# GCN target tiles 19 to 23 summed from gathered edge rows instead of dense adjacency blocks

## What was changed

The sums of tiles 19 to 23 in the GCN are made from gathered rows. Group 9 (tiles 18 and 19) sums tile 18 densely in matmuls of 125 columns and tile 19 from gathered rows; groups 10 and 11 are wholly gathered. The lists have 10, 10, 10, 10 and 9 blocks of 128 edges, so 49 gathers; each tile adds one product for its own rows. The order of the groups becomes 0, 1, 2, 10, 3, 4, 5, 11, 6, 9, 7, 8, 12. The GRU stores its output rows to a new DRAM tensor `t_pairs_s`. GpSimd waits for these stores, issues ten gathers, and then for each of the first 13 tiles one gather between the two `deviation` calls and two behind. The gathers of `t_z0` move from tiles 5 to 17 to tiles 13 to 24, one between and one behind. The store and the reload of the adjacency columns are gone, and with them the diagonal additions for tiles 19 to 23. The diff, without two one-line changes of an index:

```diff
@@ -158,6 +158,8 @@
               for i in (*range(sum(MEAN_GAPS[:n]), sum(MEAN_GAPS[:n + 1])), MEAN_FAR + n)]
 GRU_GROUPS = (0, 1, 2, 7, 3, 8, 4, 9, 5, 10, 6, 11, 12)
 GRU_ORDER = [t for g in GRU_GROUPS for t in range(2 * g, min(2 * g + 2, TILES))]
+GCN_GROUPS = (0, 1, 2, 10, 3, 4, 5, 11, 6, 9, 7, 8, 12)
+GCN_ORDER = [t for g in GCN_GROUPS for t in range(2 * g, min(2 * g + 2, TILES))]
 HOT_ORDER = [*range(MEAN_FAR, TILES), *range(FAR, MEAN_FAR)]
 Visit = namedtuple("Visit", "stage tile turn start stop")
 
@@ -166,7 +168,8 @@
 
 
     out = []
-    for stage, order, tiles in ((0, MEAN_ORDER, range(MEAN_FAR, TILES)), (1, GRU_ORDER, range(FAR, TILES - 1))):
+    for stage, order, tiles in ((0, MEAN_ORDER, range(MEAN_FAR, TILES)), (1, GRU_ORDER, range(FAR, TILES - 1)),
+                                (2, GCN_ORDER, range(HOT_AT, TILES - 1))):
         for turn, tile in enumerate(order):
             if tile in tiles:
                 start = out[-1].stop if out else 0
@@ -182,7 +185,7 @@
         if visit.stage == stage:
             for n in range(visit.start, visit.stop):
                 free = [s for s, until in enumerate(spots) if until >= visit.turn]
-                spot = min(free, key=lambda s: (last[s], s))
+                spot = min(free, key=lambda s: (stage == 2 and visit.turn < 18 <= spots[s], last[s], s))
                 out[n] = spot, last[spot]
                 last[spot] = n
     return out
@@ -193,13 +196,16 @@
 TURN_OF = {t: n for n, t in enumerate(MEAN_ORDER)}
 LATE_PAIRS = sorted(((min(TURN_OF[2 * m], TURN_OF[2 * m + 1]), m) for m in range(PAIRS - 1)), reverse=True)[:7]
 SPOTS = ([TILES] * 10 + [until for until, _ in LATE_PAIRS for _ in range(2)],
-         [TILES] * 9 + list(range(TILES - 1, 5, -1)))
+         [TILES] * 9 + list(range(TILES - 1, 5, -1)),
+         [TILES] * 5 + [15] * 17 + list(range(TILES - 1, 9, -1)))
 HOME = {n: home for stage, spots in enumerate(SPOTS) for n, home in housing(stage, spots).items()}
 LAST_OF = [max(TURN_OF[t] for t in range(2 * m, min(2 * m + 2, TILES))) for m in range(PAIRS)]
 BACK1_STEPS = [(m, b) for m in range(PAIRS - 1, -1, -1) for b in range(2)]
 BACK2_STEPS = [(m, b) for m in sorted(range(PAIRS), key=lambda m: LAST_OF[m]) for b in range(2)]
 BURST = 5
 GRU_PACE = (20,) + (5,) * (TILES - 1)
+GCN_PACE = 10, 1, 2
+FAR_Z = (0, 1, 2, 3, 20, 16, 17, 18, 19, 24, *range(4, 16), 21, 22, 23)
 DH = FEAT // HEADS
 KC = FEAT // 128
 ZW = FEAT + 2 * HEADS
@@ -615,8 +621,7 @@
     junk = k.junk[:, 0:13 * P]
     whh8 = k.whh[:, :, :].rearrange("f c n -> f (c n)").bitcast(F8)
     hots = [k.adj_all[:, n % TILES, PITCH * (HOT_AT + n // TILES):PITCH * (HOT_AT + n // TILES) + P] for n in range(GATHERS)]
-    hot_columns = k.adj[:, :, PITCH * HOT_AT:PITCH * (TILES - 1)].bitcast(U32)
-    COLUMN_TURNS = (8, 11, 14, 17, 20)
+    own_hot = k.adj[:, GATHERS % TILES, PITCH * (HOT_AT + GATHERS // TILES):PITCH * (HOT_AT + GATHERS // TILES) + P]
     rings = [[whh8[:, 2048 + 1024 * n:2048 + 1024 * (n + 1)].bitcast(F16) for n in range(4)]
              + [k.work[:, 8 * FEAT + FEAT * n:8 * FEAT + FEAT * (n + 1)].bitcast(F16) for n in range(3)]
              + [k.W1[:, n, :].bitcast(F16) for n in range(KC)]
@@ -626,6 +631,10 @@
                                      k.far_rows[:, :, :].rearrange("p k s -> p (k s)"))]
     rings.append(idle + [k.big[:, 8 * 1024 + 1024 * n:8 * 1024 + 1024 * (n + 1)].bitcast(F16) for n in range(4)]
                  + [k.pairB_all[:, GRU_ORDER[t], :] for t in SPOTS[1][9:]])
+    rings.append(idle + [w[:, :, :].rearrange("f c n -> f (c n)")[:, FEAT * n:FEAT * (n + 1)].bitcast(F16)
+                         for w, many in ((k.wih, 6), (k.whh, 5)) for n in range(many)]
+                 + [k.work[:, FEAT * n:FEAT * (n + 1)].bitcast(F16) for n in range(6)]
+                 + [k.pairA_all[:, GCN_ORDER[t], :] for t in SPOTS[2][22:]])
 
     def gathered(n):
 
@@ -654,7 +663,7 @@
     far_in = [nc.alloc_semaphore(name=f"far_in{n}") for n in range(3)]
     B = sems("back2_", "acc copied product read bias x var rstd nmr h hi lo")
     xh_in, stored = k.sems("back2_xh_in"), k.sems("stored")
-    G = sems("gru_", "columns acc copied turned turned_out product rz read gates pre new x var rstd nmr h hi lo diagonal")
+    G = sems("gru_", "acc copied turned turned_out product rz read gates pre new x var rstd nmr h hi lo diagonal")
     hold_in = [k.sem(f"gru_hold{n}") for n in range(len(hold))]
     x_in = k.sems("cell_x_in")
     C = sems("gcn_", "acc copied product read var rstd x var2 rstd2 nmr2 h turned turned_out product_z z")
@@ -754,10 +763,11 @@
             for a, b in ((0, 112), (112, P)):
                 sp.dma_start(d["pairs"][P * i + a:P * i + b, :], k.pairA[a:b, i, :]).then_inc(M["stored"], 16)
 
-        def store_columns(n):
-
-            part = slice(TILES // len(COLUMN_TURNS) * n, TILES // len(COLUMN_TURNS) * (n + 1))
-            sp.dma_start(d["columns"][:, part, :], hot_columns[:, part, :]).then_inc(G["columns"], 16)
+        def store_s(i):
+            sp.wait_ge(G["lo"], i + 1)
+            tile = GRU_ORDER[i]
+            for a, b in ((0, 112), (112, P)):
+                sp.dma_start(d["pairs_s"][P * tile + a:P * tile + b, :], k.pairB[a:b, tile, :]).then_inc(M["stored"], 16)
 
         def load_xh(p):
             if p == 0:
@@ -793,9 +803,9 @@
 
         def load_x2(i):
             sp.wait_ge(*((C["x"], i - 1) if i >= 2 else (G["x"], TILES)))
-            n = GRU_ORDER.index(i)
+            n = GRU_ORDER.index(GCN_ORDER[i])
             sp.wait_ge(stored[n % 2], turns(n, 1) + 16 * (n // 2 + 1))
-            sp.dma_start(k.xin_all[:, FEAT * (i % 2):FEAT * (i % 2 + 1)], d["x2p"][i, :, :]).then_inc(x_in[i % 2], 16)
+            sp.dma_start(k.xin_all[:, FEAT * (i % 2):FEAT * (i % 2 + 1)], d["x2p"][GCN_ORDER[i], :, :]).then_inc(x_in[i % 2], 16)
 
         sp.wait_ge(built["padded"], 65)
         sp.wait_ge(built["evicted"], len(BLOCKS))
@@ -816,8 +826,6 @@
                 load_weight(i - 3)
             if i >= 6:
                 store_g(i - 6)
-            if i in COLUMN_TURNS:
-                store_columns(COLUMN_TURNS.index(i))
             if i == 22:
                 sp.wait_ge(W["prepared"], 1)
                 sp.dma_start(names.bitcast(I32), d["src_rows"][0:TILES, :]).then_inc(indexed, 16)
@@ -853,6 +861,8 @@
         for i in range(TILES):
             sp.wait_ge(G["x"], i + 1)
             sp.dma_start(d["x2p"][GRU_ORDER[i], :, :], x2_tile[i % 2]).then_inc(stored[i % 2], 16)
+            if i >= 1:
+                store_s(i - 1)
             if i + 2 < TILES:
                 load_x1(i + 2)
             if i + len(hold) < TILES:
@@ -860,6 +870,7 @@
 
         load_x2(0)
         load_x2(1)
+        store_s(TILES - 1)
         for i in range(TILES):
             if i == 0:
                 sp.wait_ge(indexed, 64)
@@ -891,7 +902,8 @@
                 pool.wait_ge(S[rstd], per * (i + 1))
                 g.tensor_tensor(st[:, 10:11], st[:, 7:8], st[:, 9:10], ALU.mult).then_inc(S[nmr], 1)
 
-        g.iota(k.number[:, :], pattern=[[1, 32]], base=0, channel_multiplier=0, allow_small_or_imprecise_dtypes=True)
+        for p, n in enumerate(GCN_GROUPS):
+            g.iota(k.number[:, 2 * p:2 * p + 2], pattern=[[1, 2]], base=2 * n, channel_multiplier=0, allow_small_or_imprecise_dtypes=True)
         g.iota(k.index[:, :], pattern=[[0, 1]], base=0, channel_multiplier=1, allow_small_or_imprecise_dtypes=True)
         pool.wait_ge(D["plus_one"], 1)
         g.tensor_tensor(k.dinv[:, 0:TILES], k.dinv[:, 0:TILES], k.mhalf[:, 0:TILES], ALU.pow).then_inc(D["root"], 1)
@@ -905,7 +917,7 @@
         def gather(q, n, s):
 
             wait_past(pool, F["used"], max(HOME[n][1] + 1, VISITS[q - 3].stop if q >= 3 else 0))
-            g.indirect_dma_start(gathered(n), None, d["pairs"], bass.IndirectOffsetOnAxis(ap=k.far_src[:, s:s + 1], axis=0)
+            g.indirect_dma_start(gathered(n), None, d["pairs_s" if VISITS[q].stage == 2 else "pairs"], bass.IndirectOffsetOnAxis(ap=k.far_src[:, s:s + 1], axis=0)
                                  ).then_inc(landed(q)[0], 16)
 
         def rest(q, n, s):
@@ -930,16 +942,35 @@
                 before = one
             deviation(i, k.st[i % 2], G, "var", "rstd", "nmr", k.dinvu[:, GRU_ORDER[i]:GRU_ORDER[i] + 1])
 
+        def far_row(n):
+            for t in FAR_Z[n:n + 1]:
+                g.indirect_dma_start(far_z(t), None, d["z0"][:, :], bass.IndirectOffsetOnAxis(ap=idx[:, 1, t:t + 1], axis=0)
+                                     ).then_inc(T["far"], 16)
+
+        pool.wait_ge(M["stored"], 3 * 32 * TILES)
+        waiting = gathers(2)
+        for one in itertools.islice(waiting, GCN_PACE[0]):
+            gather(*one)
         for i in range(TILES):
-            deviation(i, k.st[i % 2], C, "var", "rstd")
-            deviation(i, k.st2[i % 2], C, "var2", "rstd2", "nmr2")
-            if i == 5:
+            if i == 13:
                 pool.wait_ge(T["hot"], 1)
                 pool.wait_ge(T["base"], 16)
```

(93 more changed lines are left out.)

## The computation

```python
h = jnp.maximum(_layernorm(x, axis=-1), 0.0)
x = x + _L2_gnn_ref(h, edge_index, W, b, gamma, beta)
...
def gcn_conv(x, edge_index, W, b):
    n = x.shape[0]
    loops = jnp.arange(n, dtype=edge_index.dtype)
    src = jnp.concatenate([edge_index[0], loops])
    dst = jnp.concatenate([edge_index[1], loops])
    deg = jax.ops.segment_sum(jnp.ones_like(dst, dtype=x.dtype), dst, num_segments=n)
    dinv = jnp.where(deg > 0, jax.lax.rsqrt(deg), 0.0)
    norm = dinv[src] * dinv[dst]
    h = x @ W.T
    msgs = norm[:, None] * h[src]
    out = jax.ops.segment_sum(msgs, dst, num_segments=n)
    return out + b
...
h = gcn_conv(x, edge_index, W, b)
h = layer_norm(h, gamma, beta)
h = jax.nn.relu(h)
```

## Where the time went without the edit

| what | value |
|---|---|
| median of three runs | 1222.6 us |
| time of the profiled execution | 1221.65 us, its span 1219.7 us |
| mean granted TensorE clock | 0.979 of full speed |
| PE busy | 1120.4 us (92%) |
| DVE busy | 663.2 us (54%) |
| ACT busy | 402.4 us (33%) |
| POOL busy | 366.2 us (30%) |
| chain that ended last | PE 83%, DVE 7%, POOL 4%, issue 3% |
| DMA | 119.55 MB, mean 98 GB/s |

### One profiled run, no edit

How to read it: one execution, slowest core, us unless ns; L and a number is a source line. 1 busy time by engine, 2 the same in 40 slices (tenths; PEclk the granted TensorE clock), 3 DMA queues, 4 the chain that set the end, 5 groups by cost and what they waited for, 6 DMA issues and landing times.

```text
span 1219.7 us, 22386 instructions
## 1 busy us (share of the span) xinstructions
PE 1120.4 (92%) x8799; PEld 872.3 (72%) x8799; DVE 663.2 (54%) x1938; ACT 402.4 (33%) x860; POOL 366.2 (30%) x550
## 2 busy tenths in 40 slices
PE   1699999999999996999999999999999998999980
PEld 1566666678887883566888888666767677898970
DVE  7977456783444653622354543264446565555566
ACT  3756554437655510122121121122222221221124
POOL 7830010011000006544011112665566111456210
PEclk9999999999999998999999999999999999999995
DMA  4210010006798623433455443342333221122003
GB/s 158 91 49 18 19 26 19 14 10 173 189 200 194 147 82 108 149 98 104 164 167 181 156 146 109 97 118 85 102 116 118 80 80 42 51 61 59 26 11 107
DMA packets 114247, 119.55 MB, mean 98 GB/s; under 512 B 55016, under 2 KB 92771, under 8 KB 114126
## 3 DMA queue, kind: packets, MB, share of 16 engines
q1 hardware_dynamic: 94844, 77.59, 22.8%
q0 software_dynamic: 12032, 27.45, 7.9%
q10 hardware_dynamic: 7262, 13.04, 3.1%
HBM read 65.31 MB, written 35.50 MB: 83 GB/s over the span
## 4 chain that ended last, share of the span: by engine, by line
PE 83%; DVE 7%; POOL 4%; issue 3%; ACT 1%; DMA 1%; SPq 0%; DVEq 0%; ACTq 0%; POOLq 0%
PE ps L595 22%; PE ps L554 15%; PE ps L2200 11%; PE ps L982 8%; PE ps L2224 4%; PE ps L953 3%; PE ps L1086 3%; PE ps L1088 3%; PE ps L1010 2%; PE ps L1112 2%; PE ps L1092 2%; PE ps L1090 2%; POOL pairA L1902 2%; PE ps L995 1%; PE ps L1136 1%
## 5 line engine op out<-in xcount | busy, mean ns | idle before, releaser
L595 PE MATMUL ps<-big,pairB 128*128 128x250 fp8e4 (+1 forms) x2600 | 287.4, 268 | 3.0 <-issue 2.7
L595 PEld LDWEIGHTS ps<-big,pairB 128*128 128x128 f16 x2600 | 247.1, 98 | 34.2 <-issue 3.7
L2200 PE MATMUL ps<-pairA,adj 125*125 125x512 f16 x625 | 206.1, 403 | 0.0
L886 POOL TENSOR_TENSOR st<-st,mhalf 125x1 f32<-125x1 f32 x100 | 62.8, 628 | 333.5 <-DVE st L1561 332.2
L554 PE MATMUL ps<-adj,pairB 125*128 125x250 fp8e4 (+1 forms) x1300 | 146.2, 267 | 1.2 <-DVE pairB L1623 1.2
L554 PEld LDWEIGHTS ps<-adj,pairB 125*128 125x128 f16 x1300 | 123.3, 99 | 15.6 <-DVE pairB L1623 1.5
L2137 ACT ACTIVATE adj<-ps 125x450 fp8e4<-125x450 f32 (+6 forms) x191 | 97.3, 518 | 99.6 <-PE ps L2226 99.0
L2226 PEld LDWEIGHTS ps<-wih 128*128 128x128 bf16 x615 | 84.5, 144 | 51.4 <-issue 0.3
L982 PE MATMUL ps<-pairA,adj 125*125 125x512 f16 x450 | 103.1, 386 | 10.2 <-issue 9.7
L2226 PE MATMUL ps<-wih 128*128 128x7 bf16 (+5 forms) x615 | 101.6, 178 | 0.0
L982 PEld LDWEIGHTS ps<-pairA,adj 125*125 125x125 fp8e4 x450 | 62.3, 139 | 49.4 <-issue 15.5
(11 more groups left out here) (338 smaller groups left out, 1817.5 us busy)
## 6 DMA issues: line engine op xcount, KB each, us to landing
t_adjTp<-big SPq DMA_DIRECT2D x25, 416.0 KB, 3.8
big<-t_adjTp ACTq DMA_DIRECT2D x25, 416.0 KB, 4.4
pairB<-xin SPq DMA_DIRECT2D x98, 64.0 KB, 2.0
t_pairs<-pairA SPq DMA_DIRECT2D x50, 112.0 KB
t_xh<-work SPq DMA_DIRECT2D x13, 256.0 KB
pairB<-in_x SPq DMA_DIRECT2D x5, 640.0 KB, 10.1
t_h0p<-pairB SPq DMA_DIRECT2D x5, 640.0 KB, 2.9
work<-t_xh SPq DMA_DIRECT2D x25, 128.0 KB
```

Of the source, the lines that this page charges most:

```text
L595: last = pe.matmul(out, half_pair(k, m, b)[:, FEAT * part + 128 * c:FEAT * part + 128 * (c + 1)], slots[:, s:s + n, m, 0:P, b], start=star ...
L886: g.tensor_tensor(st[:, 9:10], st[:, 8:9], k.mhalf[:, 0:1], ALU.pow).then_inc(S[rstd], 1)
L2200: last = pe.matmul(k.ps[0:P, 6 + t % 2, :], k.adj[:, j, PITCH * i:PITCH * i + P], k.pairA[:, j, :], start=(j == 0), stop=(j == TILES - 1))
```

## Timing with the edit

Slower: a run takes 0.76% more time than it did.

Ten runs of the changed kernel took 1228.72 to 1233.67 us, median 1231.19 us; ten of the kernel before, beside them, 1215.04 to 1226.84 us, median 1221.67 us. The ratio is 1.0076, with a 95% interval of 1.0055 to 1.0096: 9.5 us slower. The profiled execution took 1229.52 us.

The account below looks back on a forecast made before the run. TensorE was taken to set the GCN's pace; 14 us less work there, less 3, 3 and 4.5 us given back, saves 3.5 us: 1222.6 to 1219 us, with 1211 to 1228 us in 8 of 10 cases.

Parts of the forecast that it names:

- TensorE does 14 us less work: GCN groups 9, 10 and 11: 32.3 us of matmuls become 316 at 58 ns, 18.3 us, so 14 us less.
- 3 us of that are lost because two short groups meet the tiles' serial chain: Groups 10 and 11 fall to about 8 us, as little as two tiles' VectorE and GpSimd chain needs: 3 us of waits.
- The ten gathers cost 3 us: GCN start: ten GpSimd loads, 0.95 us each, free it near 1020 instead of 1017; first transposed tile 3 us later.
- The late last z row costs 4.5 us: GCN end, behind the last roots: 1.24 us issue, about 2 us landing, 1 us copies, then normalization, 4.5 us later.
- The stores and reloads that move lie off the path: In the other stages: moved stores and reloads lie off the path, with no time charged.
- The strongest way to the slower side: GCN, GpSimd: each load between roots delays a root 1 us; 25 tiles cost 15 us more, 1234 us; slower by over 1% 0.10.

## Looking back

### Why the prediction was wrong

Forecast were 3.5 us saved, 1219 us, with 1211 to 1228 us as the range; measured were 1231.19 us, 9.5 us lost at a ratio of 1.0076 (1.0055 to 1.0096).

The main cause is where the change puts the attention's gathered z rows. These are 25 gathers on GpSimd that the attention, which follows the GCN, needs. The change puts the last of them behind the last tile's roots, and ScalarE may not normalize that tile until it has landed. From the last tile's weight product to the end the kernel took 59.0 us instead of 47.8 us. With the z rows three to a tile, so that the last goes out at tile 21, this stretch took 46.7 us, and the ratio to the kernel before was 0.9982 instead of 1.0076. The same late z rows put alone into the kernel before made the stretch 59.4 us long and the ratio 1.0129. A second loss eats most of what TensorE saves in the three gathered groups (9.6 us): ten gathers ahead of the first root, 7.7 us. With five gathers ahead, the first gathered group one place later, the z rows three to a tile up to tile 23 and all 49 gathers kept, the ratio was 0.9947 (0.9928 to 0.9967).

The steps, one by one:

- TensorE does 14 us less work: held as work at full clock. Sixteen matmuls of 125 columns took 0.88 us, 55 ns each, and I had priced 58, so the 316 of them make it 14.9 us less, an estimate. The busy time of the page fell by 7.0 us only (1120.4 to 1113.4 us). Most of the rest went into matmuls at half clock behind the two waits below: 2.2 us more in the attention's search alone, 1.2 us in the first 12 dense matmuls.
- 3 us of that are lost because two short groups meet the tiles' serial chain: mis-sized. The three gathered groups took 31.3 us instead of 40.9 us, a gain of 9.6 us where 11 us were forecast, so the waits took 5.3 us of the 14.9 us and not 3. The first gathered group was held by GpSimd, whose time from one tile's first root to the next was 5.97 us with three gathers in it, more than the 4 us a tile that I had put on the tiles' chain: its transposes stand 5.97 us apart and it took 10.94 us, against an estimate of 7.7 us for its matmuls and projections (88 at 55 ns and 2.9 us). The half-dense one took 11.10 us, near its 10.8 us by the same estimate; the other took 9.25 us against 7.5 us.
- The ten gathers cost 3 us: mis-sized, they cost 7.7 us. I took 0.95 us for each, its busy time, and left out the 0.30 us between two. So the ten took 12.3 us, and the first transpose came 4.9 us later behind the first weight product than before (11.64 us instead of 6.75). I also stopped at that transpose. TensorE had waited 5.56 us for it and then stood at a granted clock of 0.50 (1.2 GHz) for 4.7 us, in which 12 dense matmuls took 2.50 us instead of 1.29 us; up to the second pair's product that adds 2.8 us. With five gathers ahead and a fourth one per tile, this stretch was 10.8 us long again, as before the change (10.7), but the kernel gained nothing (ratio 1.0075): GpSimd then took 7.21 us from tile to tile, and the next stretch took 17.3 us instead of 11.6 us, part of it at a granted clock of 0.55.
- The late last z row costs 4.5 us: this is the step that failed most, 11.2 us measured. The wait for the row itself was forecast nearly right, 5.2 us; its landing took 2.8 us where I had 2. Left out were the two z rows that stand in front of the last tile's first root and delay it (the root product came 8.48 us behind the weight product instead of 6.07, 2.4 us), and the clock: after the wait of 7.4 us TensorE stood at 1.2 GHz (granted 0.50), and what followed, to the end, took 3.7 us more, 2.2 of them in the attention's search (7.94 us instead of 5.69 us). That the wait alone lowers the clock is not shown: the kernel before had no such wait, and its search ran at a mean granted 0.76; with filler matmuls through nearly the whole wait the clock fell to 0.50 too.
- The stores and reloads that move lie off the path: not settled. In the profiled pair the GCN starts 3.4 us earlier after the change, but single runs of the kernel before range over 11.8 us. The stretches from the first weight product on add up to 11.0 us more, the runs to 9.5 us, so a gain of one or two microseconds ahead of them is possible and was not shown. The five variants of the changed kernel give 1.0 to 3.4 us of the same sign by the same difference, but the kernel before with late z rows, in which nothing changed ahead of the GCN, gives 3.9 us of the other sign.
- The strongest way to the slower side was named as loads between the roots holding the roots up, 1234 us. The time came near, the mechanism was wrong. With the load between the roots moved behind them the kernel was 0.9% slower still: it had stood in a wait for VectorE of 2.05 us, and without it root to root took 7.15 us instead of 5.97 us, more than the 6.81 us in which TensorE does a dense tile.

The wait for the last row can be set beside a page. From the start of the gather's issue at 1177.17 to the copy that it released at 1181.22 are 4.05 us, from the end of the issue at 1178.43 2.8 us. The Trainium skill, DMA: Bandwidth & Descriptors, section "Anatomy of one DMA — SWDGE (gpsimd) path", puts the fixed cost of such a DMA at about 2.0 us plus the bytes at 436 GB/s; for 125 rows of 1,056 bytes that is an estimate of 2.3 us by that page. The trace is above it either way, by 1.7 us from the start of the issue and by 0.5 us from its end, and the trace decides.

On the clock, two stretches of the change itself show it (the table by stretches after the change: us, busy time of PE, PEld, DVE, ACT and POOL, granted clock, DMA share, GB/s):

```profile
1168.52:1187.25 18.73, 10.45 (x46) 6.74 (x46) 6.64 (x31) 4.56 (x17) 7.84 (x10) 0.77 0.14 39
1187.25:1195.19 7.94, 7.92 (x76) 7.82 (x74) 1.50 (x3) 0.00 (x0) 0.00 (x0) 0.50 0.01 2
```

In the last stretch TensorE is busy for 7.92 of 7.94 us, all at half clock, behind one in which it was busy for 10.45 of 18.73 us. The Trainium skill, TensorE: Matmul & The Clock Gate, section "Part 1: The HAM clock gate", says that the throttled state is the default and that activity releases it. The trace agrees in the fall behind an idle stretch; here the full clock did not come back within those 7.94 us, and there the trace decides.

### What to carry to other kernels

Work taken from the bounding engine has to be fed by another one, and that engine's time per unit is what to work out: its operations, the gaps between them, and the waits it stands in. Below the bounding engine's pace (5.97 us against 6.81 us a dense tile here) it costs almost nothing, above it (7.2 us) it sets the pace; and where the bounding engine has become faster, as in the first gathered group, the same 5.97 us are too slow. A load that fits into a wait which is there anyway costs less than the same load behind it, here by 1.2 us a tile.

Look at both ends of the stage apart from its middle: here a burst ahead of the first unit and a transfer behind the last one were paid in full, and so was the lower clock of the bounding engine behind each wait (2.8 us and 3.7 us).

### What the runs showed of the hardware

An indirect gather of 128 rows of 1,024 bytes is busy on GpSimd for 0.94 to 1.03 us, but in the burst of ten they start 1.25 us apart (the first two 1.33 us), which the lists of busy time don't show.

Keeping TensorE busy through a wait did not keep its clock. With 38 filler matmuls, 8.47 of 8.50 us busy at a granted 1.00, the clock fell to 0.50 all the same behind a following stretch with 0.93 us busy of 2.30, and stayed there for the 75 matmuls of the search. With the z rows early enough that no wait was left, the same 75 ran at full clock and took 4.5 us instead of 7.9 us. In the kernel before, without the wait too, they took 5.69 us at a mean granted 0.76, so the missing wait alone does not secure the full clock.
